# Attention in a twelve-stage decoder: front work three batches ahead, stack loads by halves, loop bodies written out

## The diff under test

The front work (normalisation, projections, split) of batch n+3 is done in the second half of body n, where before that of batch n+2 was done in the first half. Where rotary positions are applied, the split itself is finished in the first heads of the next body. The queue loads the second half (heads 8 to 15) of the stack of n+1 at the start of body n, and the first half of the stack of n+2 behind the eighth `scores_k` of body n. The tail moves from heads 1, 6, 8 to heads 1, 3, 5 on TensorE. The buffer of values `va` is three deep. All bodies are written out, the first of them as a body -1, with no loop. The diff, cut (GpSimd and VectorE follow the same places; waits follow the new order):

```diff
-        va = [sb(f"va{i}", [P, TPB, H, HP]) for i in range(2)]
+        va = [sb(f"va{i}", [P, TPB, H, HP]) for i in range(3)]
...
-        def turns(e, first, body, last):
...
-                with e.Fori(s * B + 2, s * B + B - 3, 2) as n:
-                    body(n, 0, s, 2)
-                    body(n + 1, 1, s, 3)
...
         def _(sp):
...
-                maxima_rows(n, i, 1)
-                if more2:
-                    parts_to_dram(n + 2, i)
-                if more1:
-                    maxima_rows(n + 1, 1 - i, 0)
-                if more2:
-                    for j in range(2):
-                        stacks(n + 2, i, s2_, j)
-                    inputs(n + 2, i, s2_, (local + 2) % B)
+            def body(n):
+                if has(n + 1):
+                    stacks(n + 1, (n + 1) % 2, (n + 1) // B, 1)
+                if has(n):
+                    maxima_rows(n, n % 2, 1)
+                if has(n + 2):
+                    parts_to_dram(n + 2, n % 2)
+                    stacks(n + 2, n % 2, (n + 2) // B, 0)
+                if has(n + 1):
+                    maxima_rows(n + 1, (n + 1) % 2, 0)
+                inputs(n + 3)
...
         def _(dve):
...
+                    if h == 6 and has(n - 1):
+                        residual(n - 1, (n - 1) // B)
...
+                        if h == 2 and of(n + 2).rope:
+                            rest(n + 2, n % 2)
+                    if has(n + 3):
+                        if h == 6:
+                            statistics(n + 3)
+                        if h == 8:
+                            normalised(n + 3)
+                        if h == 14 and not of(n + 3).rope:
+                            rest(n + 3, (n + 3) % 2)
...
         def _(act):
...
-                act.wait_ge(s1_done.sem, s1_done.at(n - 2))
+                act.wait_ge(s1_done.sem, s1_done.at(n - 2, HH + 1))
...
+                    if h == 4 and has(n - 1):
                         outputs(n - 1)
...
+                    if has(n + 2) and n + 2 >= 2 and of(n + 2).rope:
                         if h == 1:
-                            transposed(n + 2)
...
+                            high(n + 2, n % 2, of(n + 2))
+                        if h == 4:
+                            middle(n + 2, n % 2)
+                    if has(n + 3):
+                        if h == 10:
+                            transposed(n + 3)
+                        if h == 12:
+                            projected(n + 3, (n + 3) // B)
+                        if h == (14 if of(n + 3).rope else 12):
+                            projected_v(n + 3)
+                        if not of(n + 3).rope:
+                            if h == 13:
+                                high(n + 3, (n + 3) % 2, of(n + 3))
+                            if h == 15:
+                                middle(n + 3, (n + 3) % 2)
...
         def _(pe):
...
                 for h in range(H):
-                    scores_k(n, i, s, h)
-                    if more1:
-                        scores_q(n + 1, 1 - i, s1_, h)
-                    if h == 0:
+                    if has(n):
+                        scores_k(n, n % 2, n // B, h)
+                    if has(n + 1):
+                        scores_q(n + 1, (n + 1) % 2, (n + 1) // B, h)
+                    if h == 0 and has(n):
                         maxima(n, 1)
-                    if h == 1 and prev:
-                        tail_transposes(n - 1)
-                    if more2:
+                    if has(n - 1):
                         if h == 1:
-                            transposes(n + 2)
-                        if h == 2:
-                            projections(n + 2, i, s2_)
-                        if h == (4 if layers[s2_].rope else 2):
-                            projection_v(n + 2, i, layers[s2_])
-                    if prev:
-                        if h == 6:
-                            tail_outputs(n - 1, more2)
-                        if h == 8:
-                            tail_projection(n - 1, layers[s0], more2)
-                    if more1 and h == 9:
+                            tail_transposes(n - 1)
+                        if h == 3:
+                            tail_outputs(n - 1)
+                        if h == 5:
+                            tail_projection(n - 1, of(n - 1))
+                    if h == 8 and has(n + 1):
                         maxima(n + 1, 0)
-                    if h in (5, 9, 13):
-                        values(n, i, l, (h - 5) // 4)
...
+                    if has(n + 3):
+                        if h == 10:
+                            transposes(n + 3)
+                        if h == 11:
+                            projections(n + 3, (n + 3) % 2, (n + 3) // B)
+                        if h == (13 if of(n + 3).rope else 11):
+                            projection_v(n + 3, (n + 3) % 2, of(n + 3))
```

More of the change, by code:

```diff
@@ L245, in attention @@
         clears = g.clears
-        SETUP = 2
+        SETUP = 3
         def stack_target(n, i, s):
@@ L251, in stack_target, with has, of @@
             return 64 * sum(dmas(l) for l in layers[:s]) + 8 * dmas(layers[s]) * (n - s * B - i) + 16 * dmas(layers[s])
-        def of(s, local, step):
-            return s + (local + step) // B
-        def turns(e, first, body, last):
[L260 to L263, removed]
-                with e.Fori(s * B + 2, s * B + B - 3, 2) as n:
-                    body(n, 0, s, 2)
-                    body(n + 1, 1, s, 3)
[L267 to L274, removed]
+        def has(n):
+            return 0 <= n < N
+        def of(n):
+            return layers[n // B]
         @block.sync
@@ L283, in _, with context, load_mask @@
                 sp.dma_start(dst, src).then_inc(sem, 16)
[L285 to L292, removed]
+            def context(n):
+                if n >= 2:
+                    sp.wait_ge(v_psum.sem, v_psum.at(n - 2))
+                sp.dma_start(ctxT[:, n % 2, :], g.ctxT_dram[:, n % B, :]).then_inc(ctx_in[n % 2], 16)
+            def load_mask(n, k):
+                sp.wait_ge(mask_done[k].sem, mask_done[k].at(n % B - 1))
+                sp.dma_start(mi[k][:, :, :], of(n).full_mask[k][n % B]).then_inc(mask_in[k].sem, 16)
             def parts_to_dram(n, i):
@@ L325, in maxima_rows, with inputs @@
                                  mT[i][j][a * HH:(a + 1) * HH, :]).then_inc(max_in[i][j], 16)
[L327 to L336, removed]
-            start(sp, mask_in)
[L339 to L344, removed]
+            def inputs(n):
+                if has(n + 1) and of(n + 1).cross:
+                    context(n + 1)
+                if has(n) and of(n).full_mask is not None:
+                    load_mask(n, 0)
+                if has(n - 1) and of(n - 1).full_mask is not None:
+                    load_mask(n - 1, 1)
+            start(sp, mask_in)
+            for n in range(-1, 2):
+                inputs(n)
             if fresh:
@@ L353, in _ @@
                 sp.wait_ge(setup_v, 1)
-            def first():
-                parts_to_dram(0, 0)
-                for j in range(2):
[L358 to L367, removed]
-                maxima_rows(n, i, 1)
-                if more2:
-                    parts_to_dram(n + 2, i)
-                if more1:
-                    maxima_rows(n + 1, 1 - i, 0)
-                if more2:
-                    for j in range(2):
-                        stacks(n + 2, i, s2_, j)
-                    inputs(n + 2, i, s2_, (local + 2) % B)
+            def body(n):
[9 more added lines that the diff above has]
+                inputs(n + 3)
             def last():
@@ L385, in last @@
                     sp.wait_ge(row_in, 32 + 64 * fresh)
-            first()
-            for n in range(N):
-                body(n, n % 2, n // B, n % B)
+            parts_to_dram(0, 0)
+            stacks(0, 0, 0, 0)
+            for n in range(-1, N):
+                body(n)
             last()
@@ L398, in buffers @@
             def buffers():
-                for i in range(2):
+                for i in range(3):
                     pool.memset(va[i][:, :, :, :], 0.0).then_inc(setup, 1)
                 pool.wait_ge(setup, SETUP)
-                for i in range(2):
+                for i in range(3):
                     m = pool.memset(va[i][:, :, :, DH:2 * DH], 1.0)
@@ L433, in low, with values @@
                 pool.tensor_tensor(parts[i][:, :, 2, :], qk[:, :, :], parts[i][:, :, 1, :], ALU.subtract).then_inc(lo_done.sem, 1)
-            def values(n, i, l):
+            def values(n, l):
+                i = n % 3
                 pool.wait_ge(v_done.sem, v_done.at(n))
                 pool.sem_inc(g.spare, 1)
-                pool.wait_ge(av_done.sem, av_done.at(n - 2))
+                pool.wait_ge(av_done.sem, av_done.at(n - 3))
                 pool.sem_inc(g.spare, 1)
@@ L452, in weigh @@
```

(194 more changed lines are left out.)

## What the kernel has to compute

```python
n = layernorm(x)                                  # over the 128 features
q, k, v = n @ Wq + bq, kv @ Wk + bk, kv @ Wv + bv # kv is n, or the context in a cross stage
q, k, v = (t.reshape(8, 256, 16, 8).transpose(0, 2, 1, 3) for t in (q, k, v))   # 16 heads of 8
s = einsum('bhqd,bhkd->bhqk', q, k) / sqrt(8)
# window of 128 with rotary positions (L1), causal with ALiBi and decay (L2), causal (L3), masks (cross)
p = softmax(masked(s))
x = x + einsum('bhqk,bhkd->bhqd', p, v).transpose(0, 2, 1, 3).reshape(8, 256, 128) @ Wo + bo
```

## Baseline

| what | value |
|---|---|
| time, median of 3 runs | 2744.22 us (2734.04 to 2748.86) |
| profiled execution, its own time | 2733.08 us |
| its span | 2731.4 us |
| PE busy | 2175.8 us, 80% of the span |
| DVE / ACT / POOL busy | 1590.6 / 1216.3 / 679.0 us |
| granted TensorE clock, mean | 0.886 of full speed |
| stack products, l1a, first to last | 471.3 to 863.7 us |
| stack products, l2a | 1101.5 to 1298.5 us |
| stack products, l3a | 2158.4 to 2526.6 us |

### Profiler output for the unedited kernel

The page is one execution under the profiler, slowest core; times in us unless marked ns, Lnnn a source line. Parts: engine busy times, 40 slices in busy tenths (PEclk is TensorE's granted clock), DMA queues, the critical chain, the costliest instruction groups (busy, mean ns, idle before and its releaser), DMA issues. The chain is left out here.

```text
span 2731.4 us, 51576 instructions
## 1 busy us (share of the span) xinstructions
PE 2175.8 (80%) x16527; PEld 1518.0 (56%) x16527; DVE 1590.6 (58%) x5976; ACT 1216.3 (45%) x3014; POOL 679.0 (25%) x828
## 2 busy tenths in 40 slices
PE   5758573677787798676799999999967677888898
PEld 3537452455554465455466666666655465655565
DVE  3437623555665544565577776776755566775444
ACT  3415221344555422344466666666633255555222
POOL 2121264221112000488323222232220101331000
PEclk9659786788888899799799999999988798999899
DMA  5010114223321000321000000000011233442000
GB/s 212 0 34 1 43 47 149 65 50 73 78 76 25 1 0 17 76 71 43 9 1 5 1 3 4 1 5 1 1 45 29 56 73 72 101 102 57 0 0 16
DMA packets 77909, 112.38 MB, mean 41 GB/s; under 512 B 12829, under 2 KB 57853, under 8 KB 76189
## 3 DMA queue, kind: packets, MB, share of 16 engines
q1 hardware_dynamic: 75650, 105.55, 14.8%
q0 software_dynamic: 2048, 4.20, 0.5%
HBM read 88.85 MB, written 22.18 MB: 41 GB/s over the span
## 5 line engine op out<-in xcount | busy, mean ns | idle before, releaser
L2746 ACT ACTIVATE l2x_prob<-l2x_prob,l2x_negm 128x256 f32<-128x256 f32 x512 | 254.4, 499 | 205.9 <-DVE l2x_negm L2649 205.8
L2649 DVE CUSTOM_DVE_ANT_0 l2x_prob<-l2x_s,l2x_mb 128x256 f32<-128x256 f32 x512 | 186.2, 419 | 157.2 <-PE l2x_s L2859 157.1
L2515 POOL TENSOR_TENSOR l2x_prob<-l2x_prob,l2x_rz 128x512 f32<-128x512 f32 x128 | 133.8, 1045 | 405.3 <-DVE l2x_rz L2637 405.3
L712 ACT ACTIVATE l1a_prob<-l1a_s 128x384 f32<-128x384 f32 (+1 forms) x256 | 135.1, 549 | 149.9 <-PE l1a_s L783 95.9
L712 ACT ACTIVATE l3a_prob<-l3a_s 128x384 f32<-128x384 f32 (+1 forms) x256 | 137.8, 545 | 133.6 <-PE l3a_s L783 129.9
L2661 DVE TENSOR_SCALAR l2x_probT<-l2x_pt 128x512 f32<-128x512 f32 x256 | 163.9, 681 | 0.8 <-PE l2x_pt L2872 0.8
L791 PE MATMUL l1a_s<-stack 128*128 128x256 bf16 (+1 forms) x512 | 101.9, 286 | 72.4 <-DMA stack<-in_zeros 40.1
L2859 PE MATMUL l2x_s<-l2x_qk 64*128 64x256 f32 x1024 | 146.4, 405 | 6.7 <-ACT l2x_qk L2726 4.7
L791 PE MATMUL l3a_s<-stack 128*128 128x256 bf16 (+1 forms) x512 | 99.1, 279 | 57.7 <-DMA stack<-in_zeros 53.3
L2883 PE MATMUL l2x_ob<-l2x_probT,l2x_va 128*64 128x256 f32 x1024 | 138.8, 392 | 0.0
L2872 PE MATMUL l2x_pt<-ident,l2x_prob 128*128 128x128 f32 x1024 | 132.8, 273 | 1.6 <-DVE l2x_probT L2661 1.6
(11 more groups left out here) (662 smaller groups left out, 5458.4 us busy)
## 6 DMA issues: line engine op xcount, KB each, us to landing
stack<-qk_parts SPq DMA_DIRECT2D x80, 288.0 KB
stack<-qk_parts SPq DMA_DIRECT2D x240, 96.0 KB
qk_parts<-l1a_parts SPq DMA_DIRECT2D x96, 64.0 KB, 2.0
qk_parts<-l3a_parts SPq DMA_DIRECT2D x96, 64.0 KB, 2.0
stack<-in_zeros SPq DMA_DIRECT2D x4, 896.0 KB
qk_parts<-l2a_parts SPq DMA_DIRECT2D x48, 64.0 KB, 2.0
area_a<-in_L_ffn_W SPq DMA_DIRECT2D x3, 1024.0 KB, 6.9
rows_out<-in_zeros SPq DMA_DIRECT2D x1, 2112.0 KB
```

The source lines that it names most:

```text
L712: act.activation(prob[:, h % 8, 0:l.KC], s2[h % 2][:, 0:l.KC], ACT.Exp).then_inc(exp_done.sem, 1)
L2515: pool.tensor_tensor(prob[:, k % 4, 1, :, :], prob[:, k % 4, 1, :, :], rz[:, k % 2, 1, :].unsqueeze(2).to_broadcast([P, TPB, S]), ALU.mult ...
L2649: m = dve.tensor_tensor_reduce(out=prob[:, k % 4, j, t, :], in0=s1[bank(h)][:, t * S:(t + 1) * S], in1=mb[:, i, :], scale=1.0, scalar=3e38 ...
L2746: m = act.activation(prob[:, k % 4, j, t, :], prob[:, k % 4, j, t, :], ACT.Exp, bias=negm[:, k % 2, j, t:t + 1], scale=-1.0, accum_out=row ...
```

## On the chip

New time over old: 0.9717, so faster.

The changed kernel takes 2664.22 us (2660.94 to 2669.36, 4 runs) against 2743.4 us of the kernel before in the same runs: a ratio of 0.9717, 95% interval 0.9685 to 0.9748. It is faster by some 79 us. TensorE was busy 2157.5 us (81%) and its mean granted clock was 0.904.

A forecast was written before the change was run, and what follows sets the result against it. It took TensorE as the engine the others feed, held at batch boundaries by stack loads. Gains of 118 and 30 us less 35 us gave 113 us, hence 2630 us, range 2585 to 2695.

The forecast's parts named there:

- Nearly all boundary waits go, about 118 us: TensorE's 36 waits for the next batch's stack, 133.9 us, nearly all vanish; first loads leave 11 to 20 us.
- Half a batch earlier by halves: Split computed half a batch earlier, each stack half loaded about eight heads before use: about ten microseconds to hide each load.
- No slow stretch behind each wait, some 30 us: TensorE's products right after boundary waits (0.40 us against 0.27 later) stop running slow: at most 1 us a batch gained.
- Against it, the tail's steps at heads 1, 3, 5, 20 to 40 us: Tail's closer TensorE steps leave VectorE and ScalarE less time to answer: 0.5 to 1 us lost a batch, 40 batches.
- gains little: The launch with the ALiBi factor gains little, since GpSimd's weighting holds TensorE there for 44.5 us.
- The other side, each half of a stack late by 2 us behind the writes on the queue, 2770 us: SyncE's queue: 80 half loads behind the splits' writes add 160 us where 134 go; about 2770 us, chance of slower 0.03.

## Afterwards

### Why the prediction was right in direction and range, and 34 us too low

**The main cause is the early front, and it is shown.** The front is the normalisation, projections and split of a coming batch. Before, the writes of its q and k parts to DRAM were issued until some 4 us before the batch boundary, so the load of the stack from them ended after it; TensorE stood there 36 times for 133.9 us. With the front half a batch earlier, 21.6 us in three waits are left, 112.3 us less, and the kernel is faster: 2664.22 against 2743.4 us, ratio 0.9717 (0.9685 to 0.9748). With the early front and the old order of the loads the kernel took 2668.16 us (ratio 0.9736); with the new order of the loads and the old front it took 2726.13 us (0.9953); with the loops alone written out 2735.04 us (0.9986, interval across 1). The early front was not run without the tail's earlier places and the third buffer of values, which came with it. The page "Perfetto Trace Analysis" of the Trainium skill, section "Optimization Strategy", advises to find the gaps of the engine in question, the semaphore behind each, and to make that dependency start sooner; the traces agree, with 133.9 us of such gaps before the split was made earlier and 21.6 us after.

**"Nearly all boundary waits go, about 118 us": right.** It was 112.3 us. A small term was not in the sum: 16.0 us of waits for the rows of maxima in the stack (10.0 in l1a, 3.0 in each of the others) went as well.

**"Half a batch earlier by halves": credited to two causes, and one did it.** The prediction took the halves and the early split as one. The new order of the loads without the early split mostly changed which transfer the boundary waited for: over the three launches the waits for the load fell from 133.9 to 36.5 us and those for the two rows of maxima, now issued behind the load, rose from 16.0 to 102.4 us. The page "DMA: Bandwidth & Descriptors" of the Trainium skill, section "Queues, rings and completion order", has it that each DMA engine takes descriptors in its ring's order, though a later one may finish its write before an earlier one; this trace agrees as far as it shows it: in the causal layer of l3a, right behind a load, the product that needs the rows started 3.05 us after their issue (2224.83 to 2227.88 us) and at the next boundary 1.94 us, with no load in front, at the launch's first batch, 1.17 us (2176.80 to 2177.97 us).

**"No slow stretch behind each wait, some 30 us": mis-sized.** The prediction counted on TensorE's products running faster once the waits were gone. TensorE's busy time in the three launches fell from 729.71 to 720.55 us, by 9.2 us. In l1a the mean granted clock rose from 0.86 to 0.94 and busy time fell by 14.9 us; in l3a 0.90 became 0.93 and the busy time did not move; in l2a the clock went from 0.88 to 0.86 and the busy time rose by 5.7 us. New waits take the place of the old ones, and the 128x256 product behind them at times takes 0.39 us again, for 0.27 (at 2121.76 us, behind a wait of 2.11 us). With these new waits shortened the term comes near its forecast: the busy time was 705.70 us, 24.0 below before, with the residual and the statistics moved behind head 7, and 702.78 us, 26.9 below, with the transposition of the maxima at head 9; the granted clock in l3a was 0.97 in both.

**"Against it, the tail's steps at heads 1, 3, 5, 20 to 40 us": the step that failed.** The prediction charged the change for the tail's closer steps on TensorE; the tail's two later steps wait for some 4 us in all. The loss is elsewhere, and about twice as large: the transposition of the row maxima on TensorE, which needs VectorE's last maximum of eight heads. TensorE's waits there rose from 13.7 to 93.6 us, by 79.9 us. Of these, 61.7 us are at the first half of the heads (13.7 to 75.4). The change brought that step from head 9 to head 8, and put the residual and the statistics on VectorE between the maxima of heads 6 and 7, 1.4 us of work ahead of the value that TensorE needs next. With those two placed behind head 7, and the normalisation that follows from them one head later, the kernel took 2631.25 us (ratio 0.9611) and the waits for the first half's maxima fell from 75.4 to 28.6 us. With the transposition at head 9 instead it took 2637.11 us (0.9651). The other 18.2 us are at the second half, at the start of the next body, where the wait for the stack stood before; neither of these two runs took them away (18.2 and 21.2 us), and what makes them was not tested. The prediction looked at which steps moved on TensorE, and not at what moved ahead of its supplier.

**The sum from the rows, and the luck in it.** Stack waits -112.3, maxima rows -16.0, parts of the maxima +79.9, the wait for GpSimd's weighting in l2a -14.3 (44.5 to 30.2), TensorE's busy time -9.2, and some 9 us more of waits for ScalarE's probabilities (5) and in the tail (4): -63 us, against -64.7 us measured on the three stages. Another 5.9 us of the span lie outside of them and are not explained. The terms that the prediction named came to 112.3 + 9.2 - 4 = 117.5 us, close to its 113, only because two of them were too large on opposite sides (30 us of gain for 9.2, 35 us of loss for 4): that is luck. The terms that it did not count, the maxima above all, took 54.6 us of it back.

**l2a, "gains little": right.** The launch with the ALiBi factor is 2.4 us longer. GpSimd is busy 150.25 of its 199.40 us. What TensorE no longer waits at GpSimd's weighting (14.3 us) and at loads (5.4) and rows (3.0) it mostly waits for the maxima (2.2 us before, 19.2 after), and its busy time grew by 5.7 us. With the residual and the statistics moved, the launch took 195.60 us, still only 1.4 below before.

**The other side, each half of a stack late by 2 us behind the writes on the queue, 2770 us:** it did not happen; no load but a launch's first is waited for.

### What to carry to other kernels

When a wait at a boundary is taken away, write down for each in-order engine what it now does just before every value that the bound engine needs next: a wait of the same size can come back one step further. A load is made early by making what it loads early; while that came late, its order in the queue here mostly decided which of two late transfers was waited for. Work without a deadline (a residual, statistics for a batch three ahead) belongs behind the value with one: moving 1.4 us of it by one head was worth about 1% here (0.9717 to 0.9611).

### What was not expected of the hardware

Two placements that hardly differ on paper gave back some 30 and some 20 us without any instruction removed (ratios 0.9611 and 0.9651, for 0.9717): VectorE's busy time in l3a was 245.59 us of 368.20 before and 240.45 us of 352.90 after, two thirds in both, and yet it was the engine waited for. TensorE cannot run ahead of it far: it needs VectorE's maxima at the transposition, and with that one head later it waited for one of its two score buffers instead (53.5 us in all, 9.8 in the changed kernel).

A VectorE instruction of 0.17 us, the last one for the parts of the maxima, took 1.01 to 1.13 us in nine batches of l3a where a GpSimd instruction of 1.15 to 1.17 us ran beside it, and ended each time 0.02 to 0.04 us after it. That GpSimd holds it up is how the trace reads; no run moved the one away from the other.
